# Cross-attention kernel: high halves of the MLP moved to ScalarE, and the logits' bias made for four heads at a time and spread through DRAM

**Profiler page.** How to read it: one execution, slowest core, us unless ns; L and a number is a source line. 1 busy time by engine, 2 the same in 40 slices (tenths; PEclk the granted TensorE clock), 3 DMA queues, 4 the chain that set the end, 5 groups by cost and what they waited for, 6 DMA issues and landing times.

```text
span 921.3 us, 13395 instructions
## 1 busy us (share of the span) xinstructions
PE 898.9 (98%) x4617; PEld 520.0 (56%) x4617; DVE 705.3 (77%) x1201; ACT 404.6 (44%) x1044; POOL 422.7 (46%) x432
## 2 busy tenths in 40 slices
PE   8999999999999999999999999998989999999998
PEld 6888534444445788833444444443456666666664
DVE  4988888887766898888888886685868957766445
ACT  2473375565553266257565555543412222221211
POOL 0581115455441590110746774186767754552113
PEclk9999999999999999999999999999999999999999
DMA  9935423356877615501345486803041221211001
GB/s 328 341 123 183 106 67 91 70 92 117 190 185 183 217 57 169 141 12 35 69 80 103 85 191 166 257 23 85 24 109 47 41 42 46 41 33 55 1 1 46
DMA packets 159048, 97.98 MB, mean 106 GB/s; under 512 B 129922, under 2 KB 130562, under 8 KB 157956
## 3 DMA queue, kind: packets, MB, share of 16 engines
q1 hardware_dynamic: 158404, 96.50, 40.1%
q10 hardware_dynamic: 576, 0.62, 0.2%
HBM read 61.18 MB, written 4.19 MB: 71 GB/s over the span
## 4 chain that ended last, share of the span: by engine, by line
PE 71%; DVE 10%; issue 8%; POOL 5%; DMA 3%; ACT 2%; SPq 0%; DVEq 0%; POOLq 0%
PE pair L1414 14%; PE acc L1436 14%; PE pair L1555 13%; PE kvp L1348 9%; PE kvp L1458 6%; PE pair L1370 5%; PE acc L1458 5%; POOL x L568 2%; DVE qk_bias L1254 1%; DVE vreg L1093 1%; ACT ls L752 1%; PE acc L1360 1%; DVE mx L864 1%; DVE mreg L1093 1%; DMA vreg<-weights_dram 1%
## 5 line engine op out<-in xcount | busy, mean ns | idle before, releaser
L1555 PE MATMUL pair<-mreg,qk_bias 128*128 128x512 f16 x768 | 182.2, 382 | 8.5 <-DVE qk_bias L1254 6.9
L1414 PE MATMUL pair<-mreg,hT 128*128 128x512 f16 x768 | 171.6, 379 | 2.7 <-DMA hT<-xs 2.7
L1414 PEld LDWEIGHTS pair<-mreg,hT 128*128 128x128 f16 x768 | 74.6, 98 | 96.5 <-issue 4.4
L752 ACT ACTIVATE ls<-ls,ntop 128x64 f32<-128x64 f32 x512 | 125.2, 333 | 0.0
L1555 PEld LDWEIGHTS pair<-mreg,qk_bias 128*128 128x128 f16 x768 | 74.6, 98 | 86.8 <-DVE qk_bias L1254 10.3
L726 ACT ACTIVATE qk_bias<-qk_bias,vec,dn_f 128x512 f32<-128x512 f32 x48 | 39.1, 814 | 178.1 <-DVE qk_bias L1032 178.1
L1436 PE MATMUL acc<-vreg,pt_hi 128*128 128x512 f16 x512 | 115.7, 379 | 0.6 <-DMA pt_hi<-ph 0.6
L639 POOL TENSOR_SCALAR qk_bias<-qk_bias,up 128x512 f16<-128x512 f32 x64 | 50.2, 784 | 124.8 <-ACT qk_bias L726 123.5
L578 POOL TENSOR_TENSOR ls<-ls,tot 128x1024 f32<-128x1024 f32 x32 | 61.2, 1912 | 74.6 <-DVE tot L1075 74.6
L1254 DVE SCALAR_TENSOR_TENSOR qk_bias<-qk_bias,up 128x512 f16<-128x512 f32 x64 | 71.2, 1112 | 30.2 <-POOL qk_bias L639 28.5
L1436 PEld LDWEIGHTS acc<-vreg,pt_hi 128*128 128x128 f16 x512 | 50.0, 98 | 61.3 <-DMA pt_hi<-ph 1.5
(11 more groups left out here) (173 smaller groups left out, 1525.0 us busy)
## 6 DMA issues: line engine op xcount, KB each, us to landing
vreg<-weights_dram SPq DMA_DIRECT2D x48, 512.0 KB, 5.9
ls<-w_dram SPq DMA_DIRECT2D x48, 256.0 KB, 2.9
mreg<-weights_dram SPq DMA_DIRECT2D x15, 512.0 KB, 5.6
x<-x_dram SPq DMA_DIRECT2D x4, 1024.0 KB, 5.7
vreg<-w_dram SPq DMA_DIRECT2D x4, 1024.0 KB, 5.3
mreg<-w_dram SPq DMA_DIRECT2D x4, 1024.0 KB, 7.5
y_dram<-x SPq DMA_DIRECT2D x16, 256.0 KB, 2.0
qk_bias<-rows_dram SPq DMA_DIRECT2D x2, 256.0 KB, 6.4
```

What stands on the lines that cost most here:

```text
L752: last = a.activation(ls[:, slot, at], ls[:, slot, at], ACT.Exp, bias=ntop[:, slot, h:h + 1])
L1414: last = t_.matmul(pairs[slot][:, grp * BLK:(grp + 1) * BLK], hT[:, slot, half * C + c, :], m16[:, grp * GH:(grp + 1) * GH, b, c, mhalf, : ...
L1555: last = t_.matmul(pairs[q // 2][:, (q % 2) * BLK:(q % 2 + 1) * BLK], gh[:, n % 2, half, q * P:(q + 1) * P], w[:, whalf], start=(r == 0 an ...
```

**Old kernel.**

- time, median of 3: 922.4 us (921.35 to 923.13)
- the profiled execution: time, span: 923.13 us, 921.3 us
- busy: TensorE, VectorE, GpSimd, ScalarE: 898.9, 705.3, 422.7, 404.6 us
- TensorE's granted clock over the span: 0.998
- GpSimd, high half of 128x512 (L639), 64 times: 784 ns each
- ScalarE, f16 copy of 128x512 f32 (L703), 32 times: 619 ns each
- ScalarE, eviction of a head's bias 128x256 (L688), 32 times: 399 ns each

**Computes.**

```python
h  = layer_norm(x) * ln_scale + ln_offset
qh = (h @ wq + bq).reshape(b, q_len, H, K)
kh = concat(ctx @ wk + bk, bias_k)            # 64 + 1 keys
vh = concat(ctx @ wv + bv, bias_v)
weights = softmax(einsum('bqhk,bthk->bhqt', qh, kh) / sqrt(K))
x = x + einsum('bhqt,bthk->bqhk', weights, vh) @ wo + bo     # twice
h = layer_norm(x) * s + o
x = x + gelu(h @ w_fc1 + b_fc1) @ w_fc2 + b_fc2
```

**Modification.** ScalarE makes the high half of each hidden block itself, straight behind the gelu, in place of GpSimd. The bias of the logits is made once for four heads: four products, each with 32 weight columns, write 32 output rows each of one bank; ScalarE evicts all 128 rows at once to `qrow` (in the storage of `pt_hi`) and sends one row of each group to DRAM. After the first value eviction ScalarE issues one DMA that reads the layer's 16 KB back to all 128 partitions of `qk_bias` (2 MB written). VectorE's first logits wait for that transfer in place of the evictions.

```diff
+QN, QP = 4, 32
+QT = H // QN
+        kb_d = nc.dram_tensor("kb_dram", (LAYERS, B * HS), F32).ap()
+        qrow = pt_hi[:].rearrange("p a j t -> p (a j t)").bitcast(F32).rearrange("p (t n) -> p t n", t=QT)
...
                 pool.wait_ge(s_gelu, n + 1)
-                if n >= 2:
-                    pool.wait_ge(s_fc2, n - 1)
-                g.tensor_scalar(gh[:, n % 2, 0], g32[:, n % 2], up[:, UP_G:UP_G + 1], 1.0,
-                                ALU.mult, ALU.mult).then_inc(s_ghi, 1)
...
             def m_head(l, h):
                 n = H * l + h
-                act.wait_ge(s_qkbmm, n + 1)
-                if h == GH:
-                    act.wait_ge(s_bq, H * (l + 1))
-                a.activation(qk_bias[:, :, h * S:(h + 1) * S], acc[h % 2][:, 0:BS].rearrange("p (b s) -> p b s", b=B),
-                             ACT.Copy, scale=QK_SCALE).then_inc(s_qkb, 1)
+                if h % QN == 0:
+                    u = n // QN
+                    act.wait_ge(s_qkbmm, u + 1)
+                    a.activation(qrow[:, u % QT], acc[u % 2][:, 0:BS], ACT.Copy, scale=QK_SCALE).then_inc(s_qkb, 1)
+                    act.wait_ge(s_qkb, u + 1)
+                    kb_v = kb_d[l].rearrange("(b h s) -> h b s", b=B, h=H)
+                    act.dma_start(kb_v[h:h + QN], qrow[0:P:QP, u % QT].rearrange("p (b s) -> p b s", b=B)).then_inc(s_kbw, 16)
...
+            def spread_bias(l):
+                act.wait_ge(s_kbw, 16 * QT * (l + 1))
+                act.wait_ge(s_bq, H * (l + 1))
+                act.dma_start(qk_bias[:].rearrange("p b n -> p (b n)"),
+                              kb_d[l:l + 1, :].to_broadcast([P, B * HS])).then_inc(s_kb, 16)
+
...
+
+            def g_hi(n):
+                act.wait_ge(s_gelu, n + 1)
+                if n >= 2:
+                    act.wait_ge(s_fc2, n - 1)
+                a.activation(gh[:, n % 2, 0], g32[:, n % 2], ACT.Copy, scale=up[:, UP_G:UP_G + 1]).then_inc(s_ghi, 1)
...
                     kv_evict(l, 1, j)
+                    if j == 0:
+                        spread_bias(l)
...
                 gelu(g32[:, n % 2], kvp[n % 2][:], n).then_inc(s_gelu, 1)
+                g_hi(n)
...
                     gelu(g32[:, 0], g32[:, 0], i).then_inc(s_gelu, 1)
+                    g_hi(n)
...
                     gelu(g32[:, 1], g32[:, 1], NF + i).then_inc(s_gelu, 1)
+                    g_hi(n + 1)
...
                 dve.wait_ge(s_L, 2 * n + grp + 1)
-                dve.wait_ge(s_qkb, H * (n // T + 1))
+                dve.wait_ge(s_kb, 16 * (n // T + 1))
...
             def m_head(l, h):
                 n = H * l + h
-                pe.wait_ge(s_bq, n + 1)
                 pe.wait_ge(s_kv, pair_no(l, 0, h // 2) + 1)
-                if h >= 2:
-                    pe.wait_ge(s_qkb, n - 1)
-                elif l:
-                    pe.wait_ge(s_xr, T * l)
-                t_.matmul(acc[h % 2][:, 0:BS], bq[:, h:h + 1].to_broadcast([P, P]), k_at(h),
-                          start=True, stop=True).then_inc(s_qkbmm, 1)
+                if h % QN == 0:
+                    u = n // QN
+                    pe.wait_ge(s_bq, n + QN)
+                    pe.wait_ge(s_kv, pair_no(l, 0, (h + QN - 1) // 2) + 1)
+                    if h >= 2 * QN:
+                        pe.wait_ge(s_qkb, u - 1)
+                    elif l:
+                        pe.wait_ge(s_xr, T * l)
+                    for g in range(QN):
+                        last = t_.matmul(acc[u % 2][g * QP:(g + 1) * QP, 0:BS], bq[:, h + g:h + g + 1].to_broadcast([P, QP]),
+                                         k_at(h + g), start=True, stop=True)
+                    last.then_inc(s_qkbmm, 1)
```

More of the change, by code:

```diff
@@ L227, in program @@
         s_qkb = sem("s_qkb")
+        s_kbw = sem("s_kbw")
+        s_kb = sem("s_kb")
         s_msc = sem("s_msc")
@@ L1386, in vw @@
                     elif k < 4:
-                        pe.wait_ge(s_qkb, H * (l + 1))
+                        pe.wait_ge(s_qkb, QT * (l + 1))
                     else:
```

**Effect.** New time over old: 0.9962, so close to no change.

The changed kernel took 919.19 us (median; 918.55 to 920.14) against 923.1 us (921.35 to 923.44) for the kernel before: a ratio of 0.9962, with a 95% interval of 0.9949 to 0.9974. The two profiled executions have spans of 921.3 and 916.9 us, 4.4 us apart.

A forecast was written before the change was run, and what follows sets the result against it. TensorE was taken to bound the kernel, busy for 898.9 of 921.3 us. From 922.4 us, 3 for the bias and 4 for the high halves were subtracted, giving 915.4 us; likeliest 915.5, range 909.5 to 921 us.

The forecast's parts named there:

- Two terms of the sum: Bias products in both layers, booked at 3 us gained in all; high halves in the MLP, booked at 4 us gained.
- this delay: The broadcast's 2 MB of writes, where DMA's share is 0.59, delay VectorE's weight blocks; at worst maxima come 4 us later per layer.
- the bias part: Folded keys and value stages: one bias product set for four heads, booked at 1.5 us a layer, 3 us in all.
- the maxima end just before TensorE asks for them: Value stage, first layer: VectorE, busy 27.26 of 31.7 us, finds the maxima barely in time for TensorE.
- The products: Bias in the folded keys: four 32-row products overlap, a set falling from 1.72 to about 0.6 us; eight sets give 9 us.
- VectorE would bound them: Folded keys, first layer: VectorE, already busy 31.85 of 34.4 us, will not let all 9 us of TensorE work through.
- The MLP: High halves moved to ScalarE: 4 us booked of TensorE's 6.9 us of waits for low halves.
- The reason given for the MLP: ScalarE makes the high half behind its gelu in about 0.62 against 0.78 us, without engine change or GpSimd's other work ahead.

**Why the prediction was wrong.**

The direction held: faster. The size did not: 7 us were forecast and 3.9 us came (923.1 to 919.19 us). Two terms of the sum were mis-sized, with opposite signs, and the first of them even had the wrong sign.

**The main cause: the broadcast held up the weight blocks in which VectorE looks for maxima.** The prediction named this delay, and priced it so low that the bias part was still to gain 3 us. The bias part cost 3.2 us. The 2 MB took 9.5 us to land in the first layer and 8.2 us in the second, near the head of the value stage. In the first layer two 256 KB weight blocks asked for meanwhile came after 9.6 and 9.47 us, where no block of that stage had taken more than 4.8 us before the change. VectorE stood still for 5.15 us at a stretch in the first layer and 4.0 us in the second, and the value stages grew from 33.31 and 33.48 us to 37.85 and 36.87 us. With only 0.5 MB sent in that stage and the rest later, the stages took 34.50 and 33.94 us and the kernel 913.2 us in place of 919.19 us; with 1 MB the stages took 35.67 and 34.10 us. So the bytes sent in that stage set most of the loss, in the first layer step by step.

The Trainium skill, in "DMA: Bandwidth & Descriptors", section "Issuing engines are not separate DMA queues", says that transfers started by different engines run on the same 16 DMA engines and interleave. The traces agree: the broadcast was issued by ScalarE and the weight block by SyncE, and the same block took 9.47 us beside the whole broadcast, 7.63 us beside half of it and 5.99 us beside a quarter.

**How a wait of VectorE became a wait of TensorE.** The prediction saw that the maxima end just before TensorE asks for them. The first layer of the kernel before shows it, with half a microsecond between them (start us, us):

```profile
103.03 0.16 DVE L1174 TENSOR_REDUCE lm<-mw 128x1 f32<-128x16 f32 x1
...
103.70 0.27 PE L1325 MATMUL acc<-ident,lm 128*3 128x128 f32 x1
```

That was not the only way. ScalarE's queue has the copy of a tile's rows, which needs VectorE's normalised rows, ahead of the next value eviction, so that VectorE's delay also stopped the evictions and TensorE's value products. The timeline of the changed kernel, first layer (start us, us; in brackets the idle time before it and what ended it):

```profile
91.82 0.63 ACT L713 ACTIVATE xs<-xh 128x512 f16<-128x512 f32 x1 [6.89 <-DVE xh L999]
92.36 1.55 ACT L681 ACTIVATE vreg<-kvp,kvb 128x256 f32<-128x256 f32 x4
...
93.32 8.74 PE L1369 MATMUL kvp<-ls,vreg 128*128 128x256 f32 x32 [2.37 <-ACT vreg L681]
```

and the second layer, where the maxima are late as well:

```profile
383.81 7.14 PE L1369 MATMUL kvp<-ls,vreg 128*128 128x256 f32 x32 [1.28 <-ACT vreg L681]
...
396.71 0.27 PE L1346 MATMUL acc<-ident,lm 128*3 128x128 f32 x1 [1.87 <-DVE lm L1195]
```

In the first layer the 2.37 us of waiting were followed by 32 instructions in 8.74 us, against 7.14 us for the same 32 in the second: the clock had fallen, as the windows view shows for the stretch behind the wait (the last three numbers are the granted clock, DMA's share and GB/s):

```profile
93.30:97.00 3.70, 3.68 (x10) 3.03 (x11) 3.31 (x5) 0.61 (x2) 1.13 (x3) 0.56 0.41 130
```

A granted clock of 0.56 means that most of these 3.7 us ran at the lower level, 1.2 GHz. The wait and the slower instructions behind it make 4.0 of the first layer's 4.5 us; the two waits of the second make 3.2 of its 3.4 us.

**The products were priced rightly.** Four products of 32 rows each were expected to overlap, 1.72 us falling to 0.6 us; a set took 0.57 us, so that eight sets free 9.2 us. The Trainium skill says in "TensorEngine Tiling (Array Packing)", section "Key Properties", that different tiles of the array can load weights and multiply in parallel, and the trace agrees: 0.57 us for a set is a third of 1.72 us.

**VectorE let half of it through.** The folded keys became 2.32 and 2.41 us shorter, 4.7 of the 9.2 us. That VectorE would bound them was forecast, and the trace fits that: it is busy for 32.95 of 34.47 us in the first layer, and TensorE has ten waits for its low halves of the folded keys, 3.2 us in all, where there were three, 1.5 us in all. No run changed VectorE's work there, so that this remains argued.

**The MLP was under-priced.** 4 of 6.9 us of waits were booked, and the MLP became 7.3 us shorter; with the high halves alone moved the kernel took 915.53 us. Two things were missed. First, the move removes all the first batch's waits for low halves, 5.8 us, where 4 of the whole MLP's 6.9 us were booked. There GpSimd's queue had other work ahead of the high half, and part of that work waits for VectorE. In the kernel before, the gelu at 630.30 us ended at 631.08, and its high half began at 636.77 (timeline of the kernel before):

```profile
630.30 0.78 ACT L726 ACTIVATE qk_bias<-kvp,vec,dn_f 128x512 f32<-128x512 f32 x1 [1.41 <-PE kvp L1450]
...
632.08 1.13 POOL L528 TENSOR_SCALAR ve_m<-mv_m 128x1 f32<-128x1 f32 x1 [3.09 <-DVE mv_m L985]
...
633.29 0.55 POOL L530 TENSOR_TENSOR rstd_m<-ve_m,neg_half 128x1 f32<-128x1 f32 x1
633.81 1.64 POOL L549 TENSOR_TENSOR vreg<-vreg 128x768 f16<-128x768 f32 x1
635.41 1.26 POOL L573 TENSOR_TENSOR x<-x,crow 128x512 f32<-128x512 f32 x1
...
636.77 0.69 POOL L639 TENSOR_SCALAR qk_bias<-qk_bias,up 128x512 f16<-128x512 f32 x1
...
637.56 1.13 DVE L1254 SCALAR_TENSOR_TENSOR qk_bias<-qk_bias,up 128x512 f16<-128x512 f32 x1 [4.40 <-POOL qk_bias L639]
```

Second, a wait cost more than its own length. The 3.31 us that TensorE then stood still were followed by twelve instructions in 4.41 us that elsewhere take 2.76 (timeline of the kernel before):

```profile
638.75 4.41 PE L1555 MATMUL pair<-mreg,qk_bias 128*128 128x512 f16 x12 [3.31 <-DVE qk_bias L1254]
```

The windows view of that stretch has a granted clock of 0.62:

```profile
638.70:643.20 4.50, 4.45 (x13) 1.68 (x14) 3.91 (x5) 0.00 (x0) 3.14 (x5) 0.62 0.73 136
```

The first batch's waits for low halves before the change (1.14, 3.31, 0.40 and 0.93 us, 5.8 in all) and TensorE's shorter busy time there (94.54 to 92.16 us, 2.4) make up its 8.2 us.

**The reason given for the MLP was only half right.** The prediction counted on a quicker operation, 0.62 against 0.78 us, and on being rid of GpSimd's other work ahead of it. ScalarE took 722 ns a block; GpSimd's median was 692 ns, and its mean 784 ns, as single ones took up to 1661 ns. The usual operation is no faster, and the gain is the queue: with ScalarE making only the first batch's 16 high halves and GpSimd the other 48, the kernel took 914.87 us, as much gained as with all 64. Those 48 gain nothing from the move; the last three batches took 238.69 us with it and 237.79 us without. Why they lose 0.9 us was not settled.

**What to carry to other kernels.**

Before a transfer is put where "DMA has room", look at which other transfers are in flight there and who waits for them: here a load with little slack suffered from the bytes beside it although the mean share of DMA was near 0.6. Send only the part that is needed first, and the rest in a stage in which nobody waits for loads. And when a short operation on a queue with mixed work feeds the critical path, measure the time from its input to its start, not its length: moving it to a queue where it stands right behind its input can be worth far more than a faster engine.

**What was not expected of the hardware.**

- Behind two waits of TensorE its clock was down: granted 0.56 over 3.7 us after a wait of 2.37 us, and 0.62 over 4.5 us after 3.31 us. The slower stretch added about 1.6 us to each of the two waits (8.74 against 7.14 us, 4.41 against 2.76 us). After waits of 1.28 and 1.87 us in the second layer's value stage no such loss shows (32 instructions in 7.14 us behind the first of them).
- Four f32 products of 32 output rows passed in 0.57 us, a third of the 1.72 us of four products of 128 rows.
- GpSimd's and ScalarE's times for the same 128x512 high half are within 30 ns of each other in the median (692 and 722 ns); ScalarE's lie between 721 and 725 ns, GpSimd's between 691 and 1661 ns.
